# A depthwise convolution in plain float32 on two 64-column tiles, from half strips that are partly loaded into place

## The chip, the cores and the metric

The kernel runs on one core of a Trainium2 chip. The metric is the device time of one execution in microseconds, as the median over several runs.

## The reference

The input is 16 images of 256 channels and 64 x 64 pixels. A projection makes 768 channels (q, k and v). A 5 x 5 depthwise convolution and a mixing of each 8 neighbouring channels follow, and the linear attention runs over both sets, over 32 heads of the projection and 32 of the convolved copy.

```python
qkv = jnp.einsum('bchw,oc->bohw', x, w_qkv)
dw = conv_general_dilated(qkv, w_dw, padding=[(2, 2), (2, 2)], feature_group_count=3 * TD)
agg = jnp.einsum('bgihw,goi->bgohw', dw.reshape(B, G, DIM, H, W), w_pw.reshape(G, DIM, DIM))
t = concatenate([qkv, agg], axis=1).reshape(B, h2, 3 * DIM, H * W)
q, k = relu(t[:, :, :DIM]), relu(t[:, :, DIM:2 * DIM])
v = concatenate([t[:, :, 2 * DIM:], ones], axis=2)
vk = einsum('bhen,bhdn->bhed', v, k)
out = einsum('bhed,bhdn->bhen', vk, q)
out = out[:, :, :-1] / (out[:, :, -1:] + EPS)
y = einsum('bchw,oc->bohw', out.reshape(B, 512, H, W), w_proj)
return x + (y - bn_mean) * scale + bn_beta
```

## The kernel before, in words

All work is ordered by hand: each engine has its own program with explicit waits on semaphores, and the program has four phases one after the other. `phase0_weights` transposes and splits the weights and writes the combined 8 x 8 channel, 11 x 11 tap kernels (the 5 x 5 ones with a border of zeros) to `kern_d` in HBM.

`phase1_qkv` makes q, k and v, per image and per half of the channels. Each of three parts (q, k, v) has 8 PSUM banks of 512 pixels, and a bank is six matmuls (L582; values are split into a high and a low float32r half, three products of two input tiles). ScalarE copies even banks and VectorE odd banks out of PSUM, with two copies each (`placements`, L429 and L506), into a staging tile that holds the image as 16 planes: pixels with the same row and column modulo 4. For q, VectorE also writes relu(q) to `qbuf` (L515). The staging tile goes to `grid_d` in HBM, and TensorE transposes k and v (L593) and multiplies them (L606) for the attention of the projection. The next half's first five q banks are made ahead in that stretch.

`phase2_agg` does convolution and channel mixing together, for each of 32 heads and 24 slots. A slot is one part (k, v or q) of one pair of images: 8 channels x 16 planes = 128 partitions, 2 x 256 columns. Because planes are 4 x 4 pixels apart, a 5 x 5 window touches four neighbouring blocks, so a slot is four "quadrants", each a full 128 x 128 weight matrix (`band`) over a shifted view of the grid, and each is three float32r matmuls (L985):

```python
for w, mv in split_passes(ws[0], ws[1], xs[0], xs[1]):
    last = nc.tensor.matmul(ps_c[s % RING][:], w, mv, start=(k == 0), stop=(k == 11))
```

The halves come from ScalarE (`grid_hi`, L907), from GpSimd (`grid_lo` of the left view, L794) and from VectorE (`grid_lo` of the right view, L816; also the bands, L825 to L835). ScalarE reads the convolution out of PSUM (L915 for k and v, L920 for q). In slots 2 to 17 of a head TensorE transposes the k or v result of two slots before (L994, four transposes), and after slots 13, 15, 17 and 19 it makes the products of v and k (L1009, on four 32-column tiles of the array). SP loads a chunk (four images) of the grid per two slots, ScalarE's queue stores q (L926), and a q slot is read out only once the store of two slots before has landed (`s_qst`). The windows of the kernels are loaded with eight DMAs per part (L732), the first head's 24 by ScalarE's queue.

`phase3_out` normalizes q, projects (L1425) and adds the result to x in place (`add_x`, L1304), which spreads the planes back into rows.

Of the kernel before, what the change touches and what calls it, by code (L numbers as in the profile page):

```python
# [26 lines left out]
F32 = mybir.dt.float32  # L27
# [16 lines left out]
GS = NB + 1  # L44
GRID = GS * GS
STG = NPL * GRID
# [3 lines left out]
RWIN = KROW - 3 * PADK - 3  # L50
# [208 lines left out]
def phase1_qkv(nc, keep, x_d, grid_d, q_d, n_batch):  # L259
# [13 lines left out]
    assert NHB % RING == 0 and UNITS % GROUP == 0 and STG - UNITS * 2 * P <= GS  # L273
    with ExitStack() as ctx:
# [4 lines left out]
        stage = [m.sb(f"stage_{'qkv'[j]}", [P, NPL, GS, GS]) for j in range(PARTS)]  # L279
# [27 lines left out]
        s_qst = m.sem("relu_q_stored")  # L307
        LOADS = 16 * KT

# [6 lines left out]
        def placed(j, yo, xo, rows):  # L316

            yi, xi = (yo + 2) % PATCH, (xo + 2) % PATCH
            y0, x0 = int(yo >= 2) + rows.start, int(xo >= 2)
            return stage[j][:, yi * PATCH + xi:yi * PATCH + xi + 2, y0:y0 + rows.stop - rows.start, x0:x0 + NB]  # L320

        def placements(j, bank):

            yo, first = bank // 2, bank % 2 * (NB // 2)
            made = conv_bank(j, bank)[:].rearrange("p (by bx xo) -> p xo by bx", bx=NB, xo=PATCH)
            for xo in (0, 2):
                yield placed(j, yo, xo, slice(first, first + NB // 2)), made[:, xo:xo + 2]
# [19 lines left out]
        def unit_tile(j, u, t):  # L347

            at = (2 * u + t) * P
            return stage[j][:].rearrange("p a b c -> p (a b c)")[:, at:at + P]  # L350
# [6 lines left out]
        with nc.Block() as block:  # L357
            @block.sync
            def _(sp):
                def stores(b):  # L360
                    for half in range(KT):
                        hb = (b, half)
                        for j in range(PARTS):
# [6 lines left out]
                            sp.dma_start(grid_d[b, row:row + P, :],  # L370
                                         stage[j][:].rearrange("p a b c -> p (a b c)")).then_inc(s_st[j], 16)
# [6 lines left out]
                for j in range(PARTS):  # L378
                    sp.sem_inc(s_st[j], 16)
# [9 lines left out]
                for j in range(PARTS):  # L389
                    sp.wait_ge(s_st[j], 16 * (KT * n_batch + 1))  # L390
                sp.wait_ge(s_qst, 16 * (KT * n_batch + 1))

            @block.scalar
            def _(act):
# [18 lines left out]
                def body(b, last):  # L413
                    for half in range(KT):
                        hb = (b, half)
                        split = half == KT - 1 and not last
                        for j in range(PARTS):

                            act.wait_ge(s_zero, j + 1)
                            act.wait_ge(s_st[j], upto(hb, 16) + 16)  # L420
# [29 lines left out]
            def _(pool):  # L450
# [31 lines left out]
                for j in range(PARTS):  # L482
                    set_weights(0, j)
                    nc.gpsimd.memset(stage[j][:].rearrange("p a b c -> p (a b c)"), 0.0).then_inc(s_zero, 1)
# [6 lines left out]
            def _(dve):  # L491
# [17 lines left out]
                def relu_q(hb, yo):  # L509
# [3 lines left out]
                    for xo in (0, 2):  # L513
# [993 lines left out]
```

## Time and profile before

| | |
|---|---|
| median of 3 runs | 5126.34 us (5125.04 to 5126.77) |
| profiled execution, its own time | 5125.32 us |
| its span (first to last instruction) | 5123.2 us |
| mean granted TensorE clock | 0.992 of full |
| TensorE matmul / weight load busy | 4976.6 us (97%) / 3910.9 us (76%) |
| VectorE / ScalarE / GpSimd busy | 2795.9 / 2450.4 / 2378.2 us |
| projection (phase 1) ends, convolution (phase 2) begins | about 1552 us |
| convolution ends, output phase begins | about 4062 us |

Matmuls overlap in their pipeline, so a single one's duration (0.39 us) is longer than the distance between two starts (0.23 us). What a matmul costs is read from distances between starts, and a first matmul that is shown longer than its kind has waited for its weights for the difference.

### The profile page before, as it was taken

The numbers are of one execution on the slowest core, as the hardware profiler recorded it, in microseconds if no ns is written. First come the engines' busy times: TensorE is split into PE (matmuls) and PEld (weight loads), VectorE is DVE, ScalarE is ACT, GpSimd is POOL, SyncE is SP. The second block draws the span as 40 slices with busy tenths as digits, with TensorE's granted clock in tenths as the row PEclk, the third lists the DMA queues.
The fourth block names the chain that finished last, engine by engine and source line by source line (L and its number), as shares of the span: only waits on it lengthen the run. The fifth ranks groups of instructions, "written<-read, shape, count | busy, mean of one in ns | idle before, by whom it ended". The sixth has DMA issues, their size and how long they took to land. (4 is left out here: it accounts for less than half of the span.)

```text
span 5123.2 us, 115971 instructions
## 1 busy us (share of the span) xinstructions
PE 4976.6 (97%) x41044; PEld 3910.9 (76%) x41044; DVE 2795.9 (55%) x5530; ACT 2450.4 (48%) x4038; POOL 2378.2 (46%) x1615
## 2 busy tenths in 40 slices
PE   7999999999998999999999999999999899999998
PEld 5888787887876888888888888888888666666666
DVE  5443444444334544544545445445445488888887
ACT  3334334333334555555555555555555454555554
POOL 2213213123114555555555555555555366666666
PEclk9999999999998999999999999999999999999999
DMA  5655655655544444444444444444444467777775
GB/s 233 258 211 248 262 224 240 260 230 246 230 204 131 129 140 140 129 142 138 129 144 138 134 142 132 136 143 129 137 142 131 156 247 262 262 264 267 263 262 197
DMA packets 390196, 975.26 MB, mean 190 GB/s; under 512 B 20288, under 2 KB 283296, under 8 KB 361376
## 3 DMA queue, kind: packets, MB, share of 16 engines
q1 hardware_dynamic: 318720, 905.93, 49.6%
q10 hardware_dynamic: 71424, 68.66, 4.1%
q8 instruction: 29, 0.48, 0.0%
q14 instruction: 23, 0.19, 0.0%
HBM read 542.94 MB, written 431.58 MB: 190 GB/s over the span
## 5 line engine op out<-in xcount | busy, mean ns | idle before, releaser
L794 POOL TENSOR_TENSOR grid_lo<-grid_in,grid_hi 128x544 fp32r<-128x544 f32 x768 | 1339.6, 1746 | 1165.4 <-ACT grid_hi L907 1165.3
L985 PE MATMUL ps_conv<-grid_hi,band_hi 128*128 128x512 f32 x3072 | 1262.7, 411 | 22.0 <-POOL grid_lo L794 20.7
L985 PE MATMUL ps_conv<-grid_hi,band_lo 128*128 128x512 f32 x3072 | 1213.5, 395 | 0.0
L985 PE MATMUL ps_conv<-grid_lo,band_hi 128*128 128x512 f32 x3072 | 1212.7, 395 | 0.0
L816 DVE TENSOR_TENSOR grid_lo<-grid_in,grid_hi 128x544 fp32r<-128x544 f32 x768 | 604.6, 787 | 1072.6 <-ACT grid_hi L907 1072.1
L907 ACT ACTIVATE grid_hi<-grid_in 128x1088 fp32r<-128x1088 f32 x768 | 853.4, 1111 | 58.5 <-issue 51.0
L985 PEld LDWEIGHTS ps_conv<-grid_hi,band_hi 128*128 128x128 f32 x3072 | 577.1, 188 | 145.0 <-issue 22.9
L985 PEld LDWEIGHTS ps_conv<-grid_lo,band_hi 128*128 128x128 f32 x3072 | 577.5, 188 | 138.7
L985 PEld LDWEIGHTS ps_conv<-grid_hi,band_lo 128*128 128x128 f32 x3072 | 580.1, 189 | 113.0
L582 PE MATMUL ps_qkv<-xh,wq_hi_of_half 128*128 128x512 f32 x1536 | 615.8, 401 | 20.7 <-DVE xl L556 12.6
L915 ACT ACTIVATE kv_agg<-ps_conv 128x512 f32<-128x512 f32 x512 | 305.9, 597 | 672.6 <-PE ps_conv L985 672.5
L582 PE MATMUL ps_qkv<-xl,wq_hi_of_half 128*128 128x512 f32 x1536 | 604.6, 394 | 0.0
L582 PE MATMUL ps_qkv<-xh,wq_lo_of_half 128*128 128x512 f32 x1536 | 604.0, 393 | 0.0
L1163 POOL TENSOR_TENSOR q_norm_lo<-q_raw,q_norm_hi 128x512 fp32r<-128x512 f32 x320 | 415.2, 1331 | 248.4 <-ACT q_norm_hi L1192 248.4
L462 POOL CAST wq_hi_of_half<-wq_hi 128x256 fp32r<-128x256 f32 x96 | 40.2, 419 | 1024.7 <-PE ps_qkv L582 1001.4
L1425 PE MATMUL ps_y<-q_norm_hi,mt_hi 128*128 128x512 f32 x1024 | 415.9, 406 | 40.3 <-DVE x_y L1304 40.3
L1425 PE MATMUL ps_y<-q_norm_hi,mt_lo 128*128 128x512 f32 x1024 | 402.6, 393 | 0.0
L1425 PE MATMUL ps_y<-q_norm_lo,mt_hi 128*128 128x512 f32 x1024 | 401.5, 392 | 0.0
L582 PEld LDWEIGHTS ps_qkv<-xh,wq_hi_of_half 128*128 128x128 f32 x1536 | 289.1, 188 | 95.4 <-DVE stage_q L506 20.1
L920 ACT ACTIVATE q_agg<-ps_conv 128x512 f32<-128x512 f32 x256 | 153.3, 599 | 403.6 <-PE ps_conv L985 275.7
L582 PEld LDWEIGHTS ps_qkv<-xl,wq_hi_of_half 128*128 128x128 f32 x1536 | 289.5, 188 | 61.2
L582 PEld LDWEIGHTS ps_qkv<-xh,wq_lo_of_half 128*128 128x128 f32 x1536 | 289.6, 189 | 58.8
(124 smaller groups left out, 6947.9 us busy)
## 6 DMA issues: line engine op xcount, KB each, us to landing
grid_in<-grid SPq DMA_DIRECT2D x384, 578.0 KB, 4.0
q_raw<-relu_q SPq DMA_DIRECT2D x80, 1024.0 KB, 9.5
grid<-stage_q SPq DMA_DIRECT2D x32, 2312.0 KB, 6.9
grid<-stage_k SPq DMA_DIRECT2D x32, 2312.0 KB, 6.9
grid<-stage_v SPq DMA_DIRECT2D x32, 2312.0 KB, 7.8
xraw<-in_x SPq DMA_DIRECT2D x32, 2048.0 KB, 10.6
relu_q<-qbuf SPq DMA_DIRECT2D x32, 2048.0 KB, 11.2
relu_q<-q_agg ACTq DMA_DIRECT2D x256, 256.0 KB, 2.5
```

The source lines that it names most:

```text
L462: last = nc.gpsimd.tensor_copy(now[:, j], keep[which][:, :, at:at + P])
L582: last = nc.tensor.matmul(conv_bank(j, bank)[:], w, mv, start=(k == 0), stop=(k == PARTS * KT - 1))
L794: nc.gpsimd.tensor_tensor(gl[s % RING][:, 0], columns(s, 0), gh[s % RING][:, 0].bitcast(F32), ALU.subtract).then_inc(s_gl, 1)
L816: nc.vector.tensor_tensor(gl[s % RING][:, 1], columns(s, 1), gh[s % RING][:, 1].bitcast(F32), ALU.subtract).then_inc(s_gr, 1)
L907: nc.scalar.activation(gh[s % RING][:], both_columns(s), ACT.Copy).then_inc(s_gh, 1)
L915: nc.scalar.activation(kvf[s % 3][:], ps_c[s % RING][:], ACT.Relu if jj == 0 else ACT.Copy).then_inc(s_ev, 1)
L920: nc.scalar.activation(qf[pair % 2][:].rearrange("p b n -> p (b n)"), ps_c[s % RING][:], ACT.Relu).then_inc(s_ev, 1)
L985: last = nc.tensor.matmul(ps_c[s % RING][:], w, mv, start=(k == 0), stop=(k == 11))
L1163: nc.gpsimd.tensor_tensor(nl[c % 2][:, t], qraw(c)[:, t], nh[c % 2][:, t].bitcast(F32), ALU.subtract).then_inc(s_nl, 1)
L1425: last = nc.tensor.matmul(ps_y[kt][:], w, mv, start=(t == 0 and i == 0), stop=(t == T - 1 and i == 2))
```

## The change

Phase 2's matmuls become plain float32 ones, and no halves are made. The array is used as two tiles of 64 columns: `side` 0 writes PSUM partitions 0 to 63, `side` 1 writes 64 to 127. The image is now laid out as strips of 2 rows by 8 columns, in 16 planes again, and split in a left and a right half of the strip's columns, which are two tensors in HBM. An operand has the left half planes in partitions 0 to 63 and the right half planes in 64 to 127, and there are two such copies of the grid, of which the second has its left half displaced by one column. The right half is loaded by DMA straight into both copies; the left half is loaded once to `grid_left` and ScalarE and VectorE copy it into the two copies. A slot is 3 strips x 2 sides = 6 float32 matmuls in place of 12 float32r ones. There are four buffers of chunks in place of three.

```diff
-                    k = 0
-                    for a in range(2):
-                        for b in range(2):
...
-                            for w, mv in split_passes(ws[0], ws[1], xs[0], xs[1]):
-                                last = nc.tensor.matmul(ps_c[s % RING][:], w, mv, start=(k == 0), stop=(k == 11))
-                                k += 1
+                    for r in range(STRIPS):
+                        for side in range(2):
+                            x = grid[ring(s)][:, side, images(s), r * COLS1:r * COLS1 + PLANE]
+                            last = nc.tensor.matmul(ps_c[s % RING][side * G64:(side + 1) * G64, :],
+                                                    band[jj][:, side, r], x, start=(r == 0), stop=(r == STRIPS - 1))
                     last.then_inc(s_conv, 1)
```

Loading of grid and windows, and the copies (`grid_hi`, both `grid_lo`, `band_gather` and `band_split` are gone; GpSimd has nothing to do in this phase but one memset):

```diff
-                    sp.wait_ge(s_gl, h * SLOTS + 2 * c + 2)
-                    sp.wait_ge(s_gr, h * SLOTS + 2 * c + 2)
+                    sp.wait_ge(s_conv, h * SLOTS + 2 * c + 2)
...
+                    for half, to, n in ((0, left[c % DEEP][:], GRID0), (1, grid[c % DEEP][G64:, 0], GRID1),
+                                        (1, grid[c % DEEP][G64:, 1], GRID1)):
+                        src = grid_d[half][part * CH:(part + 1) * CH, bass.ds(row, DIM), :]
+                        sem = (s_left, s_right)[half][c % DEEP]
+                        sp.dma_start(to, src.rearrange("b i (k n) -> (i k) b n", n=n)).then_inc(sem, 16)
...
+                def displaced_copy(h, s):
+
+                    dve.wait_ge(s_left[ring(s % SLOTS)], turn(h, s))
+                    to, made = left_part(s % SLOTS, 1)
+                    nc.vector.tensor_copy(to, made).then_inc(s_gr, 1)
+
+                def make_band(h, jj):
+
+                    dve.wait_ge(s_win[jj], h * 16 + 16)
+                    for half in range(2):
+                        for copy in range(2):
+                            for y in range(2):
+                                last = nc.vector.tensor_copy(band_part(jj, half, copy, y), taps(jj, half, copy, y))
+                    last.then_inc(s_band, 1)
...
+                def left_copy(h, s):
+
+                    act.wait_ge(s_left[ring(s % SLOTS)], turn(h, s))
+                    to, made = left_part(s % SLOTS, 0)
+                    nc.scalar.activation(to, made, ACT.Copy).then_inc(s_gl, 1)
...
+            row = kern_d[h * PARTS + PART[jj], 0, 0]
+            src = bass.AP(tensor=row.tensor, offset=row.offset, ap=[[0, 2], [KROW, G64], [1, RWIN]])
+            eng.dma_start(win[jj][:, 0:RWIN], src).then_inc(s_win[jj], 16)
```

In phase 1 a bank is staged with three copies in place of two, relu(q) takes four instructions per two banks in place of two, the staging tile is stored with two DMAs, and SP writes eight shifted copies of the kernels to HBM, a sixteenth per image. In phase 3 q of the convolution is loaded by two more DMAs per bank, and `add_x` steps through the rows of x by 8 elements in place of 4:

```diff
+            for x, n in ((0, 2), (2, 4), (6, 2)):
+                yield placed(j, yo, x, n, slice(first, first + NB // 2)), made[:, x:x + n]
...
+                    for x in range(0, 8, 2):
...
+                        last = nc.vector.tensor_scalar_max(to, placed(0, yo, x, 2, slice(0, NB)), 0.0)
...
-                    v = xy[par][:, kt, :].rearrange("p (by yo bx xo) -> p yo xo by bx", yo=PATCH, by=NB, bx=NB)
-                    v = v[:, yo, xo:xo + 2]
+                    v = xy[par][:, kt, :].rearrange("p (t y j a x) -> p a y x t j", y=2, j=COLS1, a=2, x=PATCH)
+                    v = v[:, c // 4, c // 2 % 2, xo:xo + 2]
```

On TensorE, in the first head's slots with transposes, the program before reads:

```order
L985 MATMUL ps_conv2<-grid_lo2,band_hi0 128x512
L985 MATMUL ps_conv2<-grid_hi2,band_hi0 128x512
L985 MATMUL ps_conv2<-grid_hi2,band_lo0 128x512
L985 MATMUL ps_conv2<-grid_lo2,band_hi0 128x512
L991 REGISTER_ALU
L992 ISA
L994 MATMUL ps_tr0<-ident,kv_agg0 128x128 x4
L974 REGISTER_ALU
L985 MATMUL ps_conv0<-grid_hi0,band_hi0 128x512
```

and the changed one, at the same place and a few slots on:

```order
L972 MATMUL ps_conv<-grid,band 64x512 x6
L978 REGISTER_ALU
L981 MATMUL ps_tr<-ident,kv_agg 128x128 x4
L972 MATMUL ps_conv<-grid,band 64x512 x6
L978 REGISTER_ALU
```

Twelve instructions of a slot became six with 64-column weights, and the four transposes, which use the whole array, still stand between two slots.

On ScalarE, at the start of phase 2 (L732 and L753 load the windows), before:

```order
L732 DMA window<-kernels 16x1x932 x24
L907 ACTIVATE grid_hi<-grid_in 128x1088 x2
L961 UNCONDITIONAL_BRANCH
L961 ISA
L906 ISA
```

and now:

```order
L753 DMA window<-kernels_displaced 128x1x953 x3
L896 ACTIVATE grid<-grid_left 64x544 x2
L949 UNCONDITIONAL_BRANCH
L949 ISA
L896 ACTIVATE grid<-grid_left 64x544
```

The first copies of the grid stood behind 24 DMA issues and now stand behind three.

## Rows read from the trace of the kernel before

**Rows 1.** The three phases: busy us (x instructions) per engine, clock, DMA share, GB/s

```profile
60.00:1540.00 1480.00, 1462.39 (x15822) 1183.46 (x15821) 602.42 (x1663) 539.15 (x1441) 351.09 (x304) 1.00 0.57 238
1600.00:4050.00 2450.00, 2448.69 (x19224) 1982.43 (x19222) 1220.85 (x2693) 1356.38 (x1765) 1318.09 (x757) 1.00 0.46 136
4120.00:5100.00 980.00, 939.70 (x5201) 649.75 (x5200) 860.38 (x943) 490.12 (x723) 645.88 (x497) 0.99 0.68 255
```

**Rows 2.** Timeline of PE, transposes between two slots: start us, us, what, count

```profile
3001.69 0.40 PE L985 MATMUL ps_conv<-grid_lo,band_hi 128*128 128x512 f32 x1
3001.92 0.60 PE L994 MATMUL ps_tr<-ident,kv_agg 128*128 128x128 f32 x4
...
3002.59 0.40 PE L985 MATMUL ps_conv<-grid_hi,band_lo 128*128 128x512 f32 x1
```

**Rows 3.** Timeline of PE, products of slot 13, and one head later

```profile
3018.10 0.60 PE L994 MATMUL ps_tr<-ident,kv_agg 128*128 128x128 f32 x4
3018.63 0.77 PE L1009 MATMUL ps_vkb<-vt_agg,kt_agg 128*32 128x33 f32 x64
...
3019.66 0.40 PE L985 MATMUL ps_conv<-grid_hi,band_lo 128*128 128x512 f32 x1
...
3096.34 0.76 PE L1009 MATMUL ps_vkb<-vt_agg,kt_agg 128*32 128x33 f32 x64
```

**Rows 4.** Timeline of PE, phase 3, plain float32 on four 32-column tiles

```profile
4303.93 1.06 PE L1396 MATMUL ps_den<-q_raw,sden 128*32 128x512 f32 x8
4304.81 1.04 PE L1396 MATMUL ps_den<-tail,sden 128*32 128x512 f32 x8
...
4306.12 0.40 PE L1425 MATMUL ps_y<-q_norm_hi,mt_lo 128*128 128x512 f32 x1
```

**Rows 5.** Timeline of PE, phase 1, transposes behind 32-column products

```profile
641.85 0.61 PE L606 MATMUL ps_vk<-vt_unit,kt_unit 128*32 128x33 f32 x32 [0.22 <-ACT vt_unit L408]
642.40 0.44 PE L593 MATMUL ps_t<-ident,stage_k 128*128 128x128 f32 x2
642.67 0.38 PE L593 MATMUL ps_t<-ident,stage_v 128*128 128x128 f32 x2
```

**Rows 6.** Timeline, start of phase 2

```profile
1552.41 16.56 ACTq L732 DMA_DIRECT2D window<-kernels  x24
...
1569.08 3.11 ACT L907 ACTIVATE grid_hi<-grid_in 128x1088 fp32r<-128x1088 f32 x3 [18.55 <-issue]
...
1572.19 0.79 PE L985 MATMUL ps_conv<-grid_hi,band_hi 128*128 128x512 f32 x1 [20.74 <-POOL grid_lo L794]
```

**Rows 7.** Timeline, phase 1, where TensorE waits for VectorE's staging

```profile
639.73 0.76 DVE L506 COPY stage_v<-ps_qkv 128x256 f32<-128x256 f32 x2 [1.99 <-PE ps_qkv L582]
...
640.54 0.54 PEld L593 LDWEIGHTS ps_t<-ident,stage_v 128*128 128x128 f32 x5 [0.21 <-DVE stage_v L506]
...
658.64 0.19 PEld L582 LDWEIGHTS ps_qkv<-xh,wq_hi_of_half 128*128 128x128 f32 x1 [0.38 <-DVE stage_q L506]
```

**Rows 8.** Groups by line: out<-in xcount | busy us, mean ns | idle before, releaser

```profile
L1304 DVE TENSOR_TENSOR x_y<-ps_y,x_y 128x512 f32<-128x512 f32 x256 | 269.1, 1076 | 58.3 <-PE ps_y L1425 58.2
L1294 DVE TENSOR_TENSOR q_raw<-q_raw,ps_rec 128x512 f32<-128x512 f32 x320 | 201.1, 685 | 2.2 <-PE ps_rec L1408 2.2
L506 DVE COPY stage_v<-ps_qkv 128x256 f32<-128x256 f32 x256 | 96.8, 420 | 254.9 <-PE ps_qkv L582 254.9
L920 ACT ACTIVATE q_agg<-ps_conv 128x512 f32<-128x512 f32 x256 | 153.3, 599 | 403.6 <-PE ps_conv L985 275.7 <-DMA relu_q<-q_agg 127.9
L848 DVE COPY vt_agg<-ps_tr 128x512 f32<-128x512 f32 x128 | 88.3, 690 | 72.8 <-PE ps_tr L994 72.8
```

**Rows 9.** DMA queues 1600:4050: packets, MB, share of 16 engines

```profile
q1 hardware_dynamic: 213776, 267.07, 37.9%
q10 hardware_dynamic: 68000, 65.55, 8.2%
```

**Rows 10.** Stores of q_agg (L926) in 1600:4050, from issue to landing

```profile
DMA to landing us min/median/max: 2.1/2.5/5.2
```

More of the change, by code:

```diff
@@ L49 @@
 KROW = DIM * PADK * PADK
[L50 removed]
+RWIN = KROW - PADK - PATCH
 BANK = 512
@@ L278, in phase1_qkv @@
         xl = m.sb("xl", [P, KT, PATCH, NB, W], F32R)
-        stage = [m.sb(f"stage_{'qkv'[j]}", [P, NPL, GS, GS]) for j in range(PARTS)]
+        stage = [m.sb(f"stage_{'qkv'[j]}", [P, STG]) for j in range(PARTS)]
         qbuf = m.sb("qbuf", [P, NPL, PLANE])
@@ L725, in load_window @@
         def load_window(eng, h, jj):
-            for i in range(DIM):
-                row = kern_d[h * PARTS + PART[jj], i]
-                src = bass.AP(tensor=row.tensor, offset=row.offset,
-                              ap=[[PADK, PATCH], [1, PATCH], [1, RWIN]])
-                eng.dma_start(win[jj][i * NPL:(i + 1) * NPL, 0:RWIN], src).then_inc(s_win[jj], 16)
-        def columns(s, shift):
-            c, half = s // 2, s % 2
-            rows = xin[c % RING][:, 2 * half:2 * half + 2].rearrange("p b y x -> p (b y) x")
-            return rows[:, :, shift:shift + NB]
@@ new lines, in taps, with band_part @@
+        def taps(jj, half, copy, y):
+            w = win[jj][half * G64:(half + 1) * G64].rearrange("p (o u w) -> p u o w", o=DIM, u=PADK)
+            at = 3 + (PATCH if half != copy else 0)
+            us = slice(3 - y, 3 - y + 2 * STRIPS, 2)
+            return w[:, us, :, slice(at, at - PATCH if at >= PATCH else None, -1)]
+        def band_part(jj, half, copy, y):
+            v = band[jj][half * G64:(half + 1) * G64, copy]
+            if jj == 2:
+                return v.rearrange("p r (o y x) -> p r y o x", o=DIM, y=2)[:, :, y]
+            return v.rearrange("p r (y o x) -> p r y o x", o=DIM, y=2)[:, :, y]
@@ L788, in _ @@
             def _(pool):
-                def grid_lo(h, s):
-                    pool.wait_ge(s_gh, h * SLOTS + s + 1)
-                    s = s % SLOTS
-                    nc.gpsimd.tensor_tensor(gl[s % RING][:, 0], columns(s, 0), gh[s % RING][:, 0].bitcast(F32),
-                                            ALU.subtract).then_inc(s_gl, 1)
-                def body(h, last):
-                    for s in range(SLOTS):
-                        if s + 2 < SLOTS or not last:
-                            grid_lo(h, s + 2)
```

233 lines of the change are left out of this document (104 added, 129 removed).

## The prediction

> **What bounds the kernel now.** I read the profile by phases first, because the engines' shares mean something only there. In the convolution phase TensorE is busy 2448.69 of 2450 us, at full granted clock, while VectorE, ScalarE and GpSimd are each busy about half the time [rows 1]. TensorE's own stream of instructions sets that phase. The same product comes back after 3096.34 - 3018.63 = 77.71 us [rows 3], which is one head; 32 heads are 2487 us. In the projection phase TensorE is busy 1462 of 1480 us [rows 1], so it bounds that phase too, with short waits for VectorE's staging copies [rows 7]. In the output phase TensorE and VectorE are nearly level, 940 and 860 of 980 us [rows 1]. So I cost the change as TensorE time in phase 2, and look at what could make TensorE wait elsewhere.
>
> **TensorE in one head, before.** Four transposes between two slots: from the last matmul before them to the second one behind them is 3002.59 - 3001.69 = 0.90 us [rows 2]. Two float32r distances (3001.92 - 3001.69, 0.232 us by the average below) are in it, so the transposes take 0.435 us, and 16 groups 7.0 us. A group of products: the transposes begin at 3018.10 and are through 0.43 us later, and the second matmul behind the products starts at 3019.66, so the first counts from 3019.43 [rows 3]; that is 0.90 us, and four are 3.6 us. What is left, 77.7 - 7.0 - 3.6 - 0.1 for the loop = 67.0 us, is 288 convolution matmuls at 0.233 us.
>
> **TensorE in one head, after.** The convolution becomes 24 x 6 = 144 plain float32 matmuls. The only plain float32 matmuls of 512 columns on column tiles in this trace are those of ps_den, on four 32-column tiles. A group of 8 records starts at 4303.93 and the next at 4304.81; the first shows 1.06 us for 1.04, so it really began 0.02 later. Eight records therefore take 0.86 us [rows 4]. One float32 matmul is two records (the products' 32 instructions are 64 records in rows 3), so 4 matmuls on 4 tiles take 0.86 us: each record streams for 0.43 us and four of them run side by side. I take 0.429, between that and two times 512 columns at 2.4 GHz. With two tiles side by side a slot is 3 strips x 2 records x 0.429 = 2.57 us in place of 12 x 0.233 = 2.79, and a head 61.8 in place of 67.0 us: 5.2 us less. I take over the side by side from four 32-column tiles to two 64-column ones, which no row shows.
>
> Against this, the array now changes between tiles and whole at each group of transposes. Whole to tiles: the products start 3018.63 where the transposes leave off at 3018.53, so 0.10 us; weights of 64 columns in place of 32 may add some 0.05. I take 0.15. Tiles to whole: the last of the 32 products starts 0.20 before the group's end, at 642.26, and the first transposes, 0.06 us longer than the 0.38 of the pair behind them, count from 642.46 [rows 5]; less the 0.03 us of a 33-column record that is 0.17, and behind ps_den it is 4306.12 - 0.23 - 4304.81 - 0.86 = 0.22 with 128-column weights [rows 4]. I take 0.17. Thirteen slots have transposes alone: 13 x 0.32 = 4.2 us. In slots 13, 15 and 17 the switches around the products are paid already and only the one before the transposes is new, less 0.05 for smaller weights behind: 0.4 us together. So a head takes 77.7 - 5.2 + 4.6 = 77.1 us, and 76.0 us with 0.4267 per record (0.3 less) and 0.26 in place of 0.32 for a pair of switches (0.8 less; 0.15 was rounded up from 0.10, and 0.17 comes from times read to 0.01). I take 76.7 between them, a head 1.0 us shorter, **-33 us** in 32 heads; the two ends are -19 and -54.
>
> **What must stay hidden in phase 2.** ScalarE loses 24 grid_hi copies and gets 24 copies of half the columns; VectorE gets plain copies for subtractions and eight small copies per band; both were half idle [rows 1]. GpSimd's work, half the phase, disappears, and it released only matmuls that were not late. SP's load of a chunk now waits for the convolution four chunks back, and is needed three chunks, some 19 us, later. These edits I cost at nothing. If a copy were late, its whole duration (under 0.8 us) would lie on TensorE in 768 slots.
>
> **The start of phase 2.** ScalarE issues 24 window DMAs for 16.56 us (0.69 each), only then makes grid_hi, and TensorE starts at 1572.19, 20 us after the phase's first instruction [rows 6]. Three issues end 14.5 us earlier. Then the data bounds: three windows and the first chunk are 2.3 MB, at 136 GB/s per 0.46 share [rows 1] some 8 us, then two copies and two bands of eight small copies, some 4 us. TensorE starts at about 1563, **-9 us** (ends -4 and -13).
>
> **Phase 1.** VectorE copies of 256 columns take 420 ns and of 512 take 690 [rows 8], so 128 columns would take 285: a bank gets two such and one of 256 in place of two of 256, +0.10 to +0.15 us. Twice per half image TensorE waits for just this: for the last v bank, 0.21 us before the transposes, and for the second q bank, 0.38 us [rows 7]. Each additional delay is exposed there: 2 x 0.125 x 32 = **+8 us** (ends 0 and +15). The longer relu(q), four instructions in place of two, falls in q banks where VectorE has 2.7 us for what will take 2.1. The displaced kernels, 47 MB read and written over the phase, find DMA engines 0.57 busy [rows 1]: nothing.
>
> **Phase 3.** More loads of the same bytes: nothing. add_x reads and writes x with a step of 16 bytes and takes 1076 ns; a product of the same size with contiguous operands takes 685 [rows 8]. The step costs 0.39 us already, and becomes 32 bytes. I take no further cost; the ends are 0 and as much again for half of the calls, 0.2 us on average.
>
> **Sum.** The profiled execution took 5125.3 us (span 5123.2 and 2.1 around it), 1 us under the median. 5125.3 - 33 - 9 + 8 = 5091, and 5092 against the median. With every term at its own end it is 5059 to 5118.
>
> **Rivals.**
> - *The two records of a matmul keep the order of the program.* If the second record of side 0 must start before the first of side 1, two still overlap, but each run of conv matmuls that is closed off by transposes or products has one step more: 17 x 0.43 = 7.3 us a head, +234, **5326**. Against it stands that four tiles ran side by side in ps_den, 8 records in two steps [rows 4]. The Trainium skill, "TensorE: Matmul & The Clock Gate", part 3, on the mechanism of tiles, states that matmuls start and end in strict order; taken for each record this is the rival, and ps_den speaks against reading it so. 7%.
> - *The tiles don't overlap at all*: 61.8 us more a head, **7070**. Only tiles of another width are in the trace. 3%.
> - *DMA becomes the bound.* Queue 1 is busy 37.9% of 77.7 us, 29.4 us a head [rows 9], of which about 4 are windows; the grid's 12 x 512 packets become 12 x 768, 38 us; with windows and stores (6.4) it is 48 of 76.7 us. It decides if the packets to 64 partitions take twice as long: 76 + 10.5 = 86.5 us, 9.8 more than TensorE, +314, **5406**. No row shows a load to half the partitions. The Trainium skill, "SBUF — State Buffer", on the DMA port swizzle, states that 64 partitions reach only half of the ports, with 196 GB/s for 1 MiB; this trace has only 128-partition loads to set beside it, and by that figure a chunk's 870 KB would need an estimated 4.4 us of the 6.4 that it has. 4%.
> - *The store of q sets the pace of the q slots.* A q slot is read out when the store issued beside the read before it has landed, after 2.5 us in the median and up to 5.2 [rows 10]; ScalarE waited for it 127.9 us in all [rows 8]. That is under the old slot of 2.79 us and just at the new one of 2.57. With three PSUM banks ScalarE may fall two slots less one read behind, 5.1 - 0.6 = 4.5 us [rows 8]. Over the six q slots that wait it decides at landings above 2.57 + 4.5/6 = 3.3 us. With 3.6, through 40% more DMA, 6 x 1.03 - 4.5 = 1.7 us a head, +54, **5146**. This is the rival on the slower side that I fear most. 9%.
> - *add_x pays for the wider step*: 256 x 0.2 us = +51, **5143**, as VectorE is level with TensorE there. 8%.
> - *The switches eat the gain*, or the start saves little: **5127**, no change. 12%.
> - *It gains more*, under 5059: 3%.
>
> **How the numbers follow.** My own case has the remaining 54%, with 5059 to 5115 as its range. Faster is that, the last rival and 1% of the one before: 0.58. Within 0.2% (10 us, from 5116 to 5137; about what a measurement of this kernel can tell from no change): 0.14. Slower: 0.28. Without the three dear rivals and a few at the edges, eight in ten lie between 5055 and 5155.
>
> **What would show it.** Head period: 76.7 us, from one product to the same one of the next head. Conv matmul records: 768 x 12 = 9216, starting in pairs 0.43 us apart. Switches of about 0.15 and 0.17 us around transposes. TensorE's first conv matmul near 1571 (1563 and the 8 us of phase 1). Waits of TensorE for stage_v and stage_q longer by 0.1 us each. add_x at 1076 ns. DMA share in phase 2 about 0.63 for 0.46. The prediction is wrong if TensorE waits in phase 2 for a load, a copy or a PSUM bank, if records of the two sides don't start together, or if add_x is longer.

## The result, and the profile after

The changed kernel takes **5605.73 us** in the median (5600.45 to 5611.64), the kernel before 5126.56 beside it: a ratio of 1.0935, 95% interval 1.0916 to 1.0954. It is 9.4% slower where 0.7% faster was predicted. The profiled execution took 5602.78 us, its span 5601.1.

By TensorE's own landmarks (start of the last product of phase 1, of the first and of the last convolution matmul, end of the span, all in us), before: 1551.3, 1572.2, 4061.9, 5123.1; after: 1552.0, 1574.8, 4526.9, 5601.0. So phase 1 costs +0.7 us, the gap at the start of phase 2 +1.9 (22.8 for 20.9), the stretch of the convolutions **+462.5** (2952.2 for 2489.7) and what follows +12.9 (1074.1 for 1061.2).

The windows of the three phases after the change; the middle one answers to the middle of [rows 1].

```profile
60.00:1540.00 1480.00, 1460.25 (x15779) 1180.58 (x15777) 643.55 (x2286) 564.66 (x1816) 351.65 (x304) 1.00 0.62 253
1600.00:4000.00 2400.00, 2113.69 (x15797) 774.57 (x15792) 538.08 (x1777) 838.89 (x1455) 0.00 (x0) 0.94 0.67 152
4600.00:5500.00 900.00, 858.76 (x4713) 595.22 (x4710) 799.72 (x857) 448.74 (x662) 583.99 (x449) 0.98 0.78 262
```

TensorE is no longer what sets phase 2: busy 2114 of 2400 us, with a mean granted clock of 0.94. VectorE and ScalarE are idle more than before, so neither of them has taken its place. The page's costliest groups say what they waited for, and its list of DMA issues how long transfers took to land (last column, median us):

```profile
L972 PE MATMUL ps_conv<-grid,band 128*64 128x512 f32 x9216 | 2242.6, 627 | 372.7 <-ACT grid L896 325.6
L896 ACT ACTIVATE grid<-grid_left 64x544 f32<-64x544 f32 x768 | 498.2, 649 | 205.1 <-DMA grid_left<-grid_left 154.6
L825 DVE COPY grid<-grid_left 64x544 f32<-64x544 f32 x768 | 311.8, 430 | 640.3 <-DMA grid_left<-grid_left 637.3
L909 ACT ACTIVATE q_agg<-ps_conv 128x512 f32<-128x512 f32 x256 | 152.5, 596 | 923.6 <-DMA relu_q_agg<-q_agg 850.2
L1295 DVE TENSOR_TENSOR x_y<-ps_y,x_y 128x512 f32<-128x512 f32 x256 | 291.2, 1161 | 46.7 <-PE ps_y L1416 45.2
...
grid<-grid_right SPq DMA_DIRECT2D x768, 272.0 KB, 6.4
grid_left<-grid_left SPq DMA_DIRECT2D x384, 306.0 KB, 11.4
...
relu_q_agg<-q_agg ACTq DMA_DIRECT2D x256, 256.0 KB, 4.9
...
window<-kernels_displaced SPq DMA_DIRECT2D x93, 476.5 KB
```

ScalarE waited 850 us for the store of q, where it was 127.9 [rows 8]; the store lands in 4.9 us (5.0 in phase 2) for 2.5 [rows 10]; the load of a left half lands in 11.4 us. The end of a head in the timeline (start us, length us, engine, count, idle before and its releaser):

```profile
3039.17 4.11 SPq L800 DMA_DIRECT2D grid_left<-grid_left  x1
3039.75 2.80 PE L972 MATMUL ps_conv<-grid,band 128*64 128x512 f32 x12
...
3041.54 0.60 ACT L909 ACTIVATE q_agg<-ps_conv 128x512 f32<-128x512 f32 x1 [7.88 <-DMA relu_q_agg<-q_agg]
3041.67 0.38 ACTq L915 DMA_DIRECT2D relu_q_agg<-q_agg  x1
3042.10 0.66 ACT L896 ACTIVATE grid<-grid_left 64x544 f32<-64x544 f32 x1
3042.81 2.79 PE L972 MATMUL ps_conv<-grid,band 128*64 128x512 f32 x12 [0.27 <-ACT grid L896]
3043.46 3.88 SPq L800 DMA_DIRECT2D grid<-grid_right  x2
...
3050.97 0.60 ACT L909 ACTIVATE q_agg<-ps_conv 128x512 f32<-128x512 f32 x1 [8.22 <-DMA relu_q_agg<-q_agg]
3051.13 0.38 ACTq L915 DMA_DIRECT2D relu_q_agg<-q_agg  x1
3051.56 0.66 ACT L896 ACTIVATE grid<-grid_left 64x544 f32<-64x544 f32 x1
3052.26 5.39 PE L972 MATMUL ps_conv<-grid,band 128*64 128x512 f32 x12 [6.66 <-ACT grid L896]
```

Three things are to be seen. A slot's 12 records take 2.80 us as shown, and slots start 2.57 us apart where nothing stands between them, as predicted: the two tiles do run side by side. ScalarE's read of q waits 8.2 us for a store, the left copy of a later slot stands behind it in ScalarE's order, and TensorE waits 6.66 us for that copy. And the slot behind the wait takes 5.39 us for the same 12 records. In that stretch, behind 6.66 us in which TensorE stood still, the granted clock is near half, 1.2 GHz instead of 2.4 (column before the last two: 0.57):

```profile
3050.00:3058.00 8.00, 5.39 (x12) 1.24 (x12) 1.58 (x4) 1.24 (x2) 0.00 (x0) 0.57 0.76 157
```

From slot to slot (means over 32 heads) most slots take the predicted time, 3.31 us with transposes. The loss is in slots 21 to 23 above all: 8.81, 7.27 and 4.39 us where 2.57 was due. Slots 1, 2 and 20 lose about 2 us together. A head takes 92.3 us behind the first one, which takes 107.8. The wait of TensorE names a copy by ScalarE, that copy stands behind a read that waits for a store, and the store points at the DMA engines, which are busy only 0.67 by the mean of all 16.

### The profile page after: what moved, and what is told of

Read it like the earlier page. It is cut to its first block and busy times, and to the rows that moved or that the text cites. A ratio compares the mean times of both kernels' runs of the same rounds, so it can differ in the third digit from the quotient of the medians.

```text
span 5601.1 us, 114284 instructions
## 1 busy us (share of the span) xinstructions
PE 5095.7 (91%) x41044; PEld 2857.7 (51%) x41044; DVE 2276.2 (41%) x5594; ACT 2133.8 (38%) x4422; POOL 1039.5 (19%) x847
## 5 line engine op out<-in xcount | busy, mean ns | idle before, releaser
L972 PE MATMUL ps_conv<-grid,band 128*64 128x512 f32 x9216 | 2242.6, 627 | 372.7 <-ACT grid L896 325.6
L972 PEld LDWEIGHTS ps_conv<-grid,band 128*64 128x64 f32 x9216 | 655.9, 142 | 1559.4 <-issue 1111.7
L896 ACT ACTIVATE grid<-grid_left 64x544 f32<-64x544 f32 x768 | 498.2, 649 | 205.1 <-DMA grid_left<-grid_left 154.6
L825 DVE COPY grid<-grid_left 64x544 f32<-64x544 f32 x768 | 311.8, 430 | 640.3 <-DMA grid_left<-grid_left 637.3
L981 PEld LDWEIGHTS ps_tr<-ident,kv_agg 128*128 128x128 f32 x2048 | 215.0, 141 | 417.1 <-issue 417.1
L847 DVE COPY kt_agg<-ps_tr 128x512 f32<-128x512 f32 x128 | 88.5, 692 | 792.9 <-PE ps_tr L981 792.8
L981 PE MATMUL ps_tr<-ident,kv_agg 128*128 128x128 f32 x2048 | 336.7, 287 | 0.0
L847 DVE COPY vt_agg<-ps_tr 128x512 f32<-128x512 f32 x128 | 88.6, 692 | 567.7 <-PE ps_tr L981 567.7
L1295 DVE TENSOR_TENSOR x_y<-ps_y,x_y 128x512 f32<-128x512 f32 x256 | 291.2, 1161 | 46.7 <-PE ps_y L1416 45.2
L478 POOL TENSOR_TENSOR xl<-xraw,xh 128x1024 fp32r<-128x1024 f32 x120 | 283.5, 2393 | 85.3 <-ACT xh L421 85.1
## 6 DMA issues: line engine op xcount, KB each, us to landing
grid_left<-grid_left SPq DMA_DIRECT2D x384, 306.0 KB, 11.4
relu_q<-qbuf SPq DMA_DIRECT2D x32, 2048.0 KB, 11.6
```

What stands on the lines that cost most here:

```text
L478: nc.gpsimd.tensor_tensor(x_target(xl, kt, yo), x_view(kt, yo), x_target(xh, kt, yo).bitcast(F32), ALU.subtract).then_inc(s_xl, 1)
L825: nc.vector.tensor_copy(to, made).then_inc(s_gr, 1)
L847: nc.vector.tensor_copy(dst, src).then_inc(s_tr[1], 1)
L896: nc.scalar.activation(to, made, ACT.Copy).then_inc(s_gl, 1)
L972: last = nc.tensor.matmul(ps_c[s % RING][side * G64:(side + 1) * G64, :], band[jj][:, side, r], x, start=(r == 0), stop=(r == STRIPS - 1))
L981: last = nc.tensor.transpose(ps_t[u % 2][:, t * P:(t + 1) * P], kvf[u % 3][:, t * P:(t + 1) * P], keep["ident"][:])
```

## Experiments

A chunk is now loaded with three DMAs, the left half once and the right half twice; they are called the trio below. **Theory A**: the three loads of a chunk are too dear for SP's queue. **Theory B**: two q buffers turn a late store into a wait, and the loads are covered. The rival to both came out of the first eight runs and is called **theory W** below. Ratios in brackets are to the kernel before in the same series of runs, 5123.6 to 5124.3 us.

*Two loads-only kernels* measure loads without any computation. The first:

> Only DMAs, nothing of the computation: ten sections one after the other, each with 15 chunks of loads that one queue may have three deep in flight (destination s_/t_ names tell the section): t_whole_alone 128 partitions x 4 x 289 elements (the load of the kernel before), t_low_alone 64 x 4 x 306 into partitions 0 to 63, t_high_alone 64 x 4 x 272 into 64 to 127, t_all272_alone and t_all306_alone on 128 partitions, t_pair (low + high), t_trio (low + high + high, the changed kernel's chunk), then t_whole_stores and t_trio_stores with a chain of 8 stores of q_agg's shape on ScalarE's queue beside them, and those stores alone. Theory A (the three loads of a chunk are dear in themselves, more than their 870 KB): the trio takes over 3.2 us a chunk, above 1.5 times the whole load at 592 KB, and a store beside the trio lands in over 4 us, beside the whole load in 3 or less. Theory B (loads are covered, the two q buffers make the loss): trio about 2.4 us a chunk, in proportion to bytes or packets at 66 ns over 16 engines (768 x 0.066 / 16 = 3.2 at most), and stores land alike beside both. If 64 partitions alone make it dear, t_low_alone takes as long as t_all306_alone with half the bytes.

Its windows (busy columns left as they are; the last two are DMA share and GB/s): all 128 partitions, partitions 0 to 63, 64 to 127, the trio of a chunk, the stores alone.

```profile
5.00:28.00 23.00, 0.00 (x0) 0.00 (x0) 1.00 1.02 322
35.00:55.00 20.00, 0.00 (x0) 0.00 (x0) 1.00 1.02 199
61.00:80.00 19.00, 0.00 (x0) 0.00 (x0) 1.00 0.82 191
...
186.00:238.00 52.00, 0.00 (x0) 0.00 (x0) 1.00 1.12 215
...
342.00:360.00 18.00, 0.00 (x0) 0.00 (x0) 1.00 0.48 137
```

Fifteen chunks of the trio took 64.2 us, 4.3 us each, against 2.0 for the load of the kernel before: theory A's size. Half the partitions give 199 GB/s where all give 322. A store beside the trio landed in 7.8 us, alone in 2.0; beside the whole load it landed in 4.7, where theory A had said 3 or less. But a chunk has 6.4 us of TensorE's time, so at 4.3 the trio alone doesn't explain the stall. The second one asks what makes half the partitions slow:

> Only DMAs, nothing of the computation; the first loads kernel gave 199 GB/s into partitions 0 to 63 and 322 GB/s into all 128. Nine sections of 15 chunks, three deep: t_a_whole (control), t_b_middle (partitions 32 to 95), t_c_even (every second partition), t_d_quarter (0 to 31), t_e_low_long (0 to 63 with packets of 2448 B), t_f_whole_long (128 with 2448 B), then halves on two queues at a time: t_g_halves_act (low on SP's, high on ScalarE's), t_h_halves_pool (high on GpSimd's) and t_i_three_act (low on SP's, high twice on ScalarE's). Theory P (a limit of each partition's or each group of partitions' write port): the quarter drops to about half of 199 GB/s, every second partition keeps more than 0 to 63 or as much, and two queues that fill both halves at once come back to 300 GB/s or more. Theory D (64-partition transfers are dear per packet): long packets bring 0 to 63 to over 300 GB/s, the quarter keeps 199, and two queues change little.

Partitions 32 to 95, every second partition, 0 to 63 with long packets, two halves on SP's and ScalarE's queues at once, and the trio split over these two queues:

```profile
35.00:50.00 15.00, 0.00 (x0) 0.00 (x0) 1.00 0.84 246
57.00:72.00 15.00, 0.00 (x0) 0.00 (x0) 1.00 0.84 248
...
94.00:113.00 19.00, 0.00 (x0) 0.00 (x0) 1.00 1.00 207
...
151.00:181.00 30.00, 0.00 (x0) 0.00 (x0) 1.00 1.11 227
...
237.00:278.00 41.00, 0.00 (x0) 0.00 (x0) 1.00 1.10 280
```

Which 64 partitions they are decides: 246 to 248 GB/s at a share of only 0.84 (the three loads that may be in flight are the limit there by all appearance) against 199 at 1.02, and a packet of 1224 B takes 66 ns against about 100. Long packets don't help (207). So it is the partitions, as theory P says. The rest of theory P failed: a quarter of the partitions (0 to 31) gave 168 GB/s at a share of 0.63 and not half of 199, and filling both halves from two queues gave 227 and not 300. Why the latter, stays open. The Trainium skill, "SBUF — State Buffer", on the DMA port swizzle, says that partitions 0 to 63 reach half of the ports; a set that spans 32 to 95, or every second partition, reaches all by its formula. These rows agree, as does its 196 GB/s for partitions 0 to 63 (199 here).

*Four q buffers* (theory B's own experiment):

```diff
+    QB = 4
...
-        qf = [m.sb(f"q_agg{i}", [P, 2, PLANE]) for i in range(2)]
+        qf = [m.sb(f"q_agg{i}", [P, 2, PLANE]) for i in range(QB)]
...
-                        act.wait_ge(s_qst[pair % 2], h * (16 * NPAIR // 2) + 16 * (pair // 2 + 1))
+                        act.wait_ge(s_qst[pair % QB], h * (16 * NPAIR // QB) + 16 * (pair // QB + 1))
```

> The changed kernel with four buffers of q_agg instead of two, so that ScalarE's read of a q slot waits for the store of four slots earlier. Theory B (the stall is the read that waits for a store, with the next left copy queued behind it): the slots 21 to 23, 20.5 us against 9.9 if they ran like the other slots, lose some 10 to 13 us a head; 5606 - 32 x 12 = about 5200. Theory A (the queue for the loads itself is late by a whole head's work): the waits move to the copies that wait for grid_left and grid_right, and the time stays above 5450.

Measured 5382.98: 223 us back, half way, between the theories. A head takes 85.2 us in the median (83.1 to 86.9 behind the first); the wait has moved from slots 21 to 23 to slots 23 and 0, and is now for `grid_right`'s load. Something of the DMA sets the pace of a head by itself.

*Right half loaded once*, GpSimd copies it to the second copy of the grid (called GpSimd's copy below):

```diff
-                    for half, to, n in ((0, left[c % DEEP][:], GRID0), (1, grid[c % DEEP][G64:, 0], GRID1),
-                                        (1, grid[c % DEEP][G64:, 1], GRID1)):
+                    for half, to, n in ((0, left[c % DEEP][:], GRID0), (1, grid[c % DEEP][G64:, 0], GRID1)):
...
+                        nc.gpsimd.tensor_copy(grid[c % DEEP][G64:, 1], grid[c % DEEP][G64:, 0]).then_inc(s_rc, 1)
```

> The changed kernel, but the right half strips are loaded once and GpSimd copies them to the second copy of the grid; two q buffers as in the change. 578 KB and 512 packets a chunk instead of 870 KB and 768. Theory A: the queue has room again, stores land in 2 to 3 us, a head takes 77 to 80 us: 5130 to 5230. Theory B alone (landing is long whatever is loaded): stays above 5450. Rival C: GpSimd's copy of 64 x 1088 elements takes over 6.4 us, or holds VectorE's copies up, and a wait for it takes the place of the loads': 5300 or more.

Measured 5379.37, 226 us back, outside the range of either theory. The time would suit rival C, but GpSimd's copy takes 1.09 us and not 6.4; between 1700 and 4000 us TensorE waits 40 us for it and 109 for ScalarE's copies. The store still lands in 4.4 us though the DMA share fell to 0.51. Both edits:

> Right half loaded once with the copy on GpSimd, and four q buffers. If A and B are two halves of one stall (late landing times two buffers) each of e1 and e3 alone takes most of it away and this one adds little to the better of them: 5110 to 5180, a head of 77 to 78 us. If only one of them is the cause, this run equals the one that removes it. If it comes below 5126 it beats both kernels.

Measured 5138.03 (1.0030, 1.0019 to 1.0042 of the kernel before): the two add up, 468 us of the 482. The time was expected, but not the sum: neither edit alone takes most of the loss away. A head takes 77.3 us.

*The right halves on GpSimd's own queue*, four q buffers:

> The changed kernel with four q buffers, and its two right-half loads are issued by GpSimd on its own queue, beside the left-half loads on SP's. If a queue works its transfers off in order and half the write ports lie idle at a time, both halves at once give the queue's time back and the time falls from 5383 to 5140 to 5200. If the DMA engines' time per packet is what is dear, it stays at 5350 to 5400.

Measured 5586.3, 203 us worse than the same on SP's queue, and in neither expected range. GpSimd's queue worked in packets of 4352 B at 342 ns, `grid_left` landed in 16.8 us for 12.9 and the store in 11.2 for 8.3. Filling both halves at once brings nothing back. As the packets changed with the queue, the run doesn't tell what the ports alone would do.

*The start of phase 2*, on top of GpSimd's copy and four buffers:

```diff
+                load_window(sp, 0, 0)
...
-                for jj in range(PARTS):
-                    load_window(act, 0, jj)
+                load_window(act, 0, 1)
                 left_copy(0, 0)
                 left_copy(0, 1)
+                load_window(act, 0, 2)
```

> The version with GpSimd's copy and four q buffers (5138), but of the first head's windows the one that the first slot needs goes first on SP's queue, the second on ScalarE's, and the third after ScalarE's first two copies. If the start of phase 2 (products of the last head of phase 1 to the first convolution 24 us) waits for three windows and five loads on one set of DMA engines, the first convolution comes 6 to 12 us sooner: 5126 to 5132. If it waits for the first loads of the grid alone: no change, 5138.

The first added line stands ahead of SP's loop. Measured 5135.17, 3 us less. The first convolution came at 1584.6, 32 us behind the last product and 9 **later** than without the edit. What made up for it is the first head: it took 79.6 us for 92.8, as TensorE no longer waits inside it for the second window. In the middle of the gap nothing but DMAs ran, and its windows gave the cause away:

```profile
1558.00:1563.00 5.00, 0.00 (x0) 0.00 (x0) 0.00 (x0) 0.00 (x0) 0.00 (x0) 0.50 0.41 92
1563.00:1568.00 5.00, 0.00 (x0) 0.00 (x0) 0.00 (x0) 0.00 (x0) 0.00 (x0) 0.50 0.28 86
1568.00:1573.00 5.00, 0.00 (x0) 0.00 (x0) 0.00 (x0) 0.00 (x0) 0.00 (x0) 0.50 0.31 92
```

Everything waits for transfers, and the DMA engines are 0.3 busy. The packet records of the changed kernel show why: the 128 packets of a window (3812 B) run with 1.9 of them in flight at a time, for 14.3 us; before, those of a window (3728 B) with 3.3, for 6.5 us. The load's source pattern is 2 x 64 x 953, and the outermost dimension has two elements. **Theory W**: such a load lies on two of the 16 DMA engines, and each later load or store has to get its packets for these two past it. Its experiment in the loads-only form:

> Only DMAs, nothing of the computation. Six loads of a window each in five forms, one waited for before the next: w_one_2x64 (the changed kernel's: one DMA, 2 x 64 x 953, the first step of length zero), w_two_64 (two DMAs of 64 x 953), w_one_128 (one DMA of 128 x 953), w_one_4x32 and w_eight_4x4 (the kernel before: eight DMAs of 4 x 4 x 932); then a window followed by a load of the left half, in the first form (w_one_2x64 with low_after_one_2x64) and the second. If the count of the outermost dimension is the number of DMA engines a load is spread on: one_2x64 lands in 10 to 11 us (64 packets of 0.15 us on each of two engines), one_4x32 in half of that, two_64 and one_128 in 2 to 4 us; low_after_one_2x64 lands in 10 us or more, low_after_two_64 in 4 to 6. If it is the repeated source rows (step zero) or the length of the packets: one_4x32 takes as long as one_2x64, and two_64, which reads them twice as well, is no better than half.

Windows of the forms 2 x 64 x 953, two of 64 x 953, 128 x 953, 4 x 32 x 953 and eight of 4 x 4 x 932, and the load of a left half behind the first two forms (last column: landing):

```profile
5.00:74.00 69.00, 0.00 (x0) 0.00 (x0) 1.00 0.11 42
76.00:101.00 25.00, 0.00 (x0) 0.00 (x0) 1.00 0.48 117
102.00:120.00 18.00, 0.00 (x0) 0.00 (x0) 1.00 0.48 153
122.00:172.00 50.00, 0.00 (x0) 0.00 (x0) 1.00 0.19 58
174.00:222.00 48.00, 0.00 (x0) 0.00 (x0) 1.00 0.18 59
```

```profile
low_after_one_2x<-in_x SPq DMA_DIRECT2D x6, 306.0 KB, 21.3
low_after_two<-in_x SPq DMA_DIRECT2D x6, 306.0 KB, 6.2
```

One load each takes 11.9, 4.4, 3.2, 8.6 and 8.4 us. Shares of 0.11 and 0.19 are 2 and 3 of 16 engines with the pauses between loads counted; while packets flow, 2.0 and 3.8 of them are in flight. The 4 x 32 form took 0.72 of the time of the first where half was expected, as its packets are longer (0.20 us for 0.16). The eight DMAs of 4 x 4 have 3.6 packets in flight together, so they seem to share the same few engines. The repeated source rows are not the cause, since the two DMAs of 64 x 953 read them twice as well. The left half lands 15 us later behind the first form. The Trainium skill, "DMA: Bandwidth & Descriptors", in the section on why a DMA increments its semaphore by 16, gives the rule: a DMA uses the largest number of engines, up to 16, that divides the slowest dimension of both sides. By it 2 x 64 gets two engines and 4 x 32 four; the trace agrees (2.0 and 3.8 packets in flight).

*In the kernel*, the window as two DMAs of 64 x 953, with the wait for it, and nothing else:

```diff
-            src = bass.AP(tensor=row.tensor, offset=row.offset, ap=[[0, 2], [KROW, G64], [1, RWIN]])
-            eng.dma_start(win[jj][:, 0:RWIN], src).then_inc(s_win[jj], 16)
+            src = bass.AP(tensor=row.tensor, offset=row.offset, ap=[[KROW, G64], [1, RWIN]])
+            for half in range(2):
+                eng.dma_start(win[jj][half * G64:(half + 1) * G64, 0:RWIN], src).then_inc(s_win[jj], 16)
...
-                    dve.wait_ge(s_win[jj], h * 16 + 16)
+                    dve.wait_ge(s_win[jj], h * 32 + 32)
```

> The changed kernel, but each load of a window (128 packets of 3812 B in one DMA whose source pattern is 2 x 64 x 953) is written as two DMAs of 64 x 953. Theory W: in the changed kernel the 128 packets of such a load keep 1.96 DMA engines busy for 14.2 us (before: 3.5 engines for 6 to 7 us), so that the 16ths of each later load and store that lie on these two engines land late; with the packets spread over the engines a window takes 1 to 3 us, grid_left lands in about 5 us instead of 11.4 and the time falls to 5120 to 5250, with loads, copies and q buffers as in the change. Theory A (the three loads of a chunk at 85 to 95 ns a packet are too much for the queue): stays above 5450.

Measured 5290.89 (1.0321, 1.0306 to 1.0337): 315 us back from one address pattern, 41 us short of the range that theory W gave. A window's packets now take 2.9 us for 14.3, with 11.6 in flight, and `grid_left` lands in 4.1 us for 11.4. What is left is theory B's: the store lands in 4.6 us, ScalarE waits for it, and TensorE for the copy behind (in all, times, longest, between 1700 and 4000 us):

```profile
PE ps_conv L973 <- ACT grid L897: 121.4, 57, 3.8
```

With four q buffers on top:

> The run before this one with four q buffers. Theory W: a few more us where the store still lands late beside loads, 5110 to 5150. Theory A: 5350 or more, as with four q buffers alone (5383).

Measured **5108.46** (0.9968, 0.9956 to 0.9980), 0.3% faster than the kernel before. Its head takes 77.0 us, and ScalarE waits for no store between 1700 and 4000 us. The same with the second load taken away and two buffers:

> Windows in two DMAs, right half loaded once and copied by GpSimd, two q buffers. If the second right-half load beside the stores is what makes them land late (4.6 us; 2.2 in the run with GpSimd's copy, split windows and four buffers): the stall of slots 0 to 2 goes and the time is within 15 us of that run's 5116 (its own start is some 1 us worse). If two buffers are too few whatever the landing: 5250 to 5300.

Measured 5115.78, with the store landing in 2.2 us. So two q buffers are enough when the chunk's loads are light, and the loads are affordable when there are four; together they cost 182 us (5290.9 - 5108.5). How the late store reaches TensorE is asked with the two DMAs per window, two buffers, the trio, and each left copy made one slot earlier:

```diff
-                        if s + 2 < SLOTS or not last:
-                            left_copy(h, s + 2)
+                        if s + 3 < SLOTS or not last:
+                            left_copy(h, s + 3)
...
+                left_copy(0, 2)
```

> Windows in two DMAs, two q buffers, the loads of the change, and ScalarE makes each left copy one slot earlier (three ahead instead of two). If the waiting read of q reaches TensorE mainly by the copy queued behind it: half or more of the 182 us goes, 5110 to 5200. If it reaches it by the PSUM buffers that the late read holds (three of them): 5270 to 5291, as without the edit.

Measured 5236.28: 55 of the 182 us, between the two expectations. The copy's place behind the read is a part of it; I take the remainder for the late read itself (the three PSUM buffers, and the copy again once the delay is over a slot), which no run separates.

*The end*, with the add of phase 3 in its old order (on GpSimd's copy and four buffers). This kernel leaves out putting the pixels into their new places, so it is no version to use and serves to time the add alone:

> The version with GpSimd's copy and four q buffers, with the add of phase 3 written in the order of the kernel before (the pixels of the result then stand in other places; this part of the computation is changed). If the wider step of the new order (1158 ns against 1077 each, 256 of them, 21 us of VectorE) sets the end of phase 3, its tail falls from 1069.6 us to 1061: 5129. If VectorE has the slack: 5138 as it is.

Measured 5130.14 for 5138.03: 8 us. The add takes 1078 ns for 1160, and the tail behind the last convolution matmul is 1064.7 us for 1069.6, so 5 of the 8 us are seen there.

*The best of all*, windows in two DMAs, four q buffers and the new start, with GpSimd's copy and without:

> Windows in two DMAs, right half copied by GpSimd, four q buffers, and the first window first on SP's queue. Theory W: at the start of phase 2 the first window lands in 3 to 4 us and not in 20 or 28, so that the first convolution stands about 12 us behind the last product instead of 23 to 32: 5120 to 5128, perhaps below the kernel before. Theory A: as with GpSimd's copy and four buffers, 5135.

> As the run before this one, but with the two right-half loads of the change instead of GpSimd's copy. Theory W: the second right-half load has its cover back, so the same time within 0.2%. If the 292 KB more per chunk cost something of their own once the windows are out of the way, it shows here: above the run before by more than 10 us.

Measured 5115.85 with the copy and **5104.50** without (0.9956, 0.9942 to 0.9970). The second right-half load is thus hidden here, where the same time was expected for both; GpSimd's copy is the dearer way by 11 us, through a head of 77.3 for 77.0. Why the head is longer, no run tells. The fastest kernel in its own rows: the group of the convolution, phase 2, and the first convolution:

```profile
L975 PE MATMUL ps_conv<-grid,band 128*64 128x512 f32 x9216 | 2099.7, 598 | 16.7 <-DMA grid<-grid_right 12.1
```

```profile
1700.00:4000.00 2300.00, 2295.83 (x18140) 902.72 (x18140) 606.07 (x2018) 971.94 (x1675) 0.00 (x0) 1.00 0.84 182
```

```profile
1553.89 1.19 SPq L755 DMA_DIRECT2D window<-kernels_displaced  x2
...
1565.21 3.68 PE L975 MATMUL ps_conv<-grid,band 128*64 128x512 f32 x8 [12.07 <-DMA grid<-grid_right]
```

The convolution matmuls wait 16.7 us in the whole phase instead of 372.7, and their 9216 records are busy 2099.7 us instead of 2242.6. In these 143 us TensorE was at work but slower. By all appearance that is its granted clock, which was 0.94 in the changed kernel's phase 2 and is 1.00 here; no run separates it. The DMA share is 0.84, higher than in the kernel that stalled at 0.67.

| windows | q buffers | right half | us |
|---|---|---|---|
| one DMA of 2 x 64 | 2 | loaded twice (the change) | 5605.7 |
| one DMA | 4 | loaded twice | 5383.0 |
| one DMA | 2 | loaded once | 5379.4 |
| one DMA | 4 | loaded once | 5138.0 |
| two DMAs of 64 | 2 | loaded twice | 5290.9 |
| two DMAs | 4 | loaded twice | 5108.5 |
| two DMAs | 2 | loaded once | 5115.8 |
| two DMAs, new start | 4 | loaded once | 5115.9 |
| two DMAs, new start | 4 | loaded twice | 5104.5 |

## Why the prediction was wrong

**TensorE's own time was right.** Head 76.7 us predicted, 77.0 once nothing stalls it. The records start in pairs 0.43 us apart, a slot takes 2.57 us, and 3.31 with transposes (2.57 + 0.43 + 0.31, where 0.32 was taken for the two switches). The rivals on record order and on no overlap are out.

**The step that failed** is "These edits I cost at nothing", for the loads: in the changed kernel TensorE waited 372.7 us in the convolution, with each head 15 us longer than the 77.0 that its own work takes. The prediction did the DMA as one sum, packet times over 16 engines, "48 of 76.7 us", with "about 4" for windows. That sum was short, since packets to 64 partitions took 87 ns for 66: a share of 0.67 of a head of 92.3 us is 62 us, and 0.84 of 77.0 in the fastest kernel is 65. Even so it is under 76.7. What it hides is where the packets lie.

Worked out for one of the two engines that a window uses, as an estimate: three windows are 3 x 64 packets at 0.212 us (their mean in the changed kernel), 41 us; a 16th of the chunks' packets, 576 at 0.087, is 50; of the stores, 128 at 0.051, is 6.5. That is 97 us in a head of 76.7. Packet times overlap somewhat (shares of up to 1.12 in the loads-only kernel), so the bound is near 97 / 1.12 = 87 us, and the kernel with four q buffers takes 85.2 a head. With the right half loaded once the same sum is 384 x 0.087 + 41 + 6.5 = 81, or 72 after the same division, under TensorE's 77; with two q buffers that kernel still takes 85.2, by the late store (4.4 us). With the window spread, 8 packets each at 0.259, the sum is 63 us. The sum rests on measured packets; that the two engines are the same for all windows and serve the other loads too is inferred from the landings (`low_after` 21.3 against 6.2).

**The rival on the DMA bound** named the right resource and the wrong reason. It needed packets of twice the time to reach 86.5 us over all 16 engines; they took 1.3 times. The number 5406 stands near the 5383 of the run with four q buffers by accident.

**The rival on the store of q** came true in its condition and failed in its size. Its mark was a landing of 3.3 us. Landings were 5.0 us in the change and 4.6 with the windows spread, and the wait cost 182 us there, not 54 (5092 to 5146). By its own formula, 4.6 would be 6 x 2.03 - 4.5 = 7.7 us a head, 246 us: more than the 182, so the formula is rough, and the mis-sized term is the landing, taken at 3.6 "through 40% more DMA". It also left out that the left copy stands behind the waiting read on ScalarE; a slot earlier, it gives 55 us back. And it left out the clock: behind a wait of 6.66 us a slot took 5.39 us for 2.80 in the changed kernel.

**The start of phase 2**: predicted 9 us sooner, came 1.9 later. "Three issues end 14.5 us earlier" failed: in the changed kernel ScalarE's three issues took 15.5 us, the third of them 13.8, while the windows before it were under way. With the windows spread, six issues take 4 us. With the trio and four q buffers the gap is then 14.3 us for 20.9, and 12.3 in the new order: 8.6 us sooner, the predicted size. With the right half loaded once it is 10.9 in the order of the change and 12.9 in the new one, so the spread windows bring this and not the order. The late windows cost inside the first head as well, which took 107.8 us where the later ones took 92.3; in the fastest kernel it is 78.9 for 77.0.

**Phase 1**: +8 predicted, +0.7 measured (last products at 1550.2 to 1554.9 in all versions, so not told from nothing). The copies cost what was estimated (287 ns for 285). The two waits grew by less than was taken, stage_v's from 0.21 to 0.28 us; over the phase TensorE's weight loads wait 1.9 us longer for stage_v and 2.8 for stage_q. So the term was mis-sized, and its 5 us don't show in the length of the phase.

**Phase 3**: nothing predicted, with add_x as a rival at 51 us. The add takes 1161 ns for 1076, 22 us of VectorE, of which 8 us reach the time of the kernel and 5 the tail. The tail is 11.6 us longer in the fastest kernel than in the one before; where the rest comes from was not tried (the loads of q in more DMAs are one candidate).

**Summed up**, against the kernel before, the fastest version's span is 20.3 us shorter: -25.0 in the stretch of convolutions (-33 predicted), -8.6 at the start (-9), +1.7 in phase 1 (+8), +11.6 in the tail (0).

## What to carry to other kernels

Before a load is called hidden, count its packets for the DMA engine that gets most of them. In these runs the outermost dimension of the load's pattern told on how many of the 16 it lay (2 of 2 x 64, 4 of 4 x 32, 12 to 13 packets in flight with 64 or 128), and a 0.67 share of all 16 says nothing of two of them. A zero-step dimension of 2 in front cost 315 us here, and 275 with four q buffers; with two DMAs and four q buffers no wait of TensorE for it is left. And where a buffer's release is a store, ask how long it lands beside the new loads, and which work of the same engine stands behind the wait.

## What the runs showed that was not expected

- A load to partitions 0 to 63 runs at 199 GB/s, to 32 to 95 at 246 with the engines 0.84 busy.
- Two halves on two queues at once: 227 GB/s; the trio of a chunk over two queues 280, on one queue 215.
- In the changed kernel 64 of SP's 972 DMA issues between 1700 and 4000 us took over 3 us, up to 6.4, where 0.6 is usual. With the windows spread none took over 1.1.
- A window that comes late costs in the first head: 92.8 us for 77.3 in the kernel with GpSimd's copy and four q buffers, 79.6 when the first windows were issued in another order.
- GpSimd's 64 x 1088 copies (1.09 us) cost the kernel 11 us though no wait for them shows.
